# A thirty-pass recurrence: two products per half joined into one 256-column product, one square per slot, a loop body of four passes

**Profiler page.** One profiled execution on the slowest core, in us unless ns is written; L12 is line 12 of the kernel. 1 busy time (PEld: TensorE's weight loads), 2 busy tenths in 40 slices (PEclk: granted clock), 3 DMA queues, 4 the chain that ended last, 5 costly groups with the idle time before them and its releaser, 6 DMA issues.

```text
span 512.1 us, 10040 instructions
## 1 busy us (share of the span) xinstructions
PE 463.0 (90%) x3071; PEld 290.6 (57%) x3071; DVE 335.9 (66%) x890; ACT 340.5 (66%) x892; POOL 154.7 (30%) x160
## 2 busy tenths in 40 slices
PE   2999988888898889887899999999999988799996
PEld 1543325453352442532898999999999954455323
DVE  2656744372462652734699999999999948956664
ACT  1235663557548556575799999999999965026662
POOL 4710300300000000000477777777777722002000
PEclk9999999998999999999799999999999999988999
DMA  6329200000000000000000000000000000000651
GB/s 258 81 77 283 67 1 0 1 0 19 16 13 5 16 18 16 0 0 0 1 1 0 0 0 0 0 0 0 0 0 0 0 0 2 3 1 0 140 112 42
DMA packets 11826, 15.02 MB, mean 29 GB/s; under 512 B 3136, under 2 KB 10624, under 8 KB 11552
## 3 DMA queue, kind: packets, MB, share of 16 engines
q1 hardware_dynamic: 11152, 13.43, 9.4%
q10 hardware_dynamic: 144, 1.22, 0.6%
q0 software_dynamic: 512, 0.13, 0.3%
HBM read 14.12 MB, written 0.66 MB: 29 GB/s over the span
## 4 chain that ended last, share of the span: by engine, by line
issue 45%; PE 25%; POOL 21%; DVE 4%; ACT 3%; DMA 1%; POOLq 1%; ACTq 0%
PE ps L580 25%; POOL f_rstd_sb L562 18%; POOL ids L544 1%; DVE act_h L1276 1%; POOL wide L554 1%; ACT squares L1084 1%; DMA idx<-token_idx 1%; ACT logs L1089 1%; DVE space L1282 1%; DVE space L1276 1%; POOLq L561 1%; POOLq L559 0%; DMA ids<-id_table,idx 0%; DVE norm_tmp L1282 0%; ACT rstd L1093 0%
## 5 line engine op out<-in xcount | busy, mean ns | idle before, releaser
L562 POOL TENSOR_TENSOR f_rstd_sb<-f_sumsq,minus_half 128x4 f32<-128x4 f32 x120 | 120.8, 1007 | 199.5 <-DVE f_sumsq L1539 199.5
L580 PE MATMUL ps<-ct,space 128*128 128x128 f32 x496 | 92.6, 311 | 1.5 <-ACT space L1192 1.3
L1282 DVE SCALAR_TENSOR_TENSOR space<-ps,f_c_gain,space 128x128 f32<-128x128 f32 x240 | 73.1, 346 | 15.1 <-ACT space L1182 8.4
L580 PEld LDWEIGHTS ps<-ct,space 128*128 128x128 f32 x496 | 69.6, 191 | 13.8 <-ACT space L1192 7.2
L580 PE MATMUL ps<-f_w,space 128*128 128x128 f32 x480 | 74.4, 278 | 0.0
L1192 ACT ACTIVATE space<-space 128x128 f32<-128x128 f32 x240 | 67.8, 309 | 1.8 <-DVE space L1282 0.4
L580 PEld LDWEIGHTS ps<-f_w,space 128*128 128x128 f32 x480 | 64.3, 195 | 0.0
L1187 ACT ACTIVATE f_squares<-ps 128x128 f32<-128x128 f32 x240 | 62.5, 277 | 2.0 <-PE ps L580 1.6
L1182 ACT ACTIVATE space<-ps,f_c 128x256 f32<-128x256 f32 x120 | 55.3, 461 | 1.5 <-PE ps L580 1.2
L837 PE MATMUL ps<-ct,space 128*128 128x128 f32 x240 | 52.2, 300 | 1.2 <-DVE space L1276 1.2
L1539 DVE TENSOR_REDUCE f_sumsq<-f_squares 128x4 f32<-128x260 f32 x120 | 49.6, 414 | 2.0 <-ACT f_squares L1187 2.0
(11 more groups left out here) (248 smaller groups left out, 688.3 us busy)
## 6 DMA issues: line engine op xcount, KB each, us to landing
wide<-share_dram SPq DMA_DIRECT2D x12, 256.0 KB, 6.6
wide<-id_dram SPq DMA_DIRECT2D x3, 768.0 KB, 7.5
space<-id_dram SPq DMA_DIRECT2D x3, 768.0 KB, 7.0
ct<-consts ACTq DMA_DIRECT2D x1, 1192.0 KB, 6.0
wt<-weights SPq DMA_DIRECT2D x1, 1150.0 KB, 8.5
la<-layer_a SPq DMA_DIRECT2D x4, 225.5 KB, 2.6
lb<-layer_b SPq DMA_DIRECT2D x4, 194.5 KB, 2.4
space<-id_dram SPq DMA_DIRECT2D x3, 256.0 KB, 4.3
```

Of the source, the lines that this page charges most:

```text
L562: nc.gpsimd.tensor_tensor(f_rstd_sb[:, g, :], f_sumsq[:, g, :], minus_half[:, :], ALU.pow).then_inc(f_rstd, 1)
L580: return nc.tensor.matmul(o, l, r, start=start, stop=stop, **kw)
L1282: return V.scalar_tensor_tensor(out=o, in0=a, scalar=s, in1=b, op0=op0, op1=op1)
```

**Old kernel.**

- time, median of 3 runs: 514.24 us (509.29 to 515.03)
- the profiled execution's own time: 514.24 us
- its span in the profile: 512.1 us
- mean granted TensorE clock: 0.979
- TensorE busy: 463.0 us (90%)
- ScalarE busy: 340.5 us (66%)
- VectorE busy: 335.9 us (66%)
- GpSimd busy: 154.7 us (30%)
- 300 to 400 us, within the recurrence: TensorE, ScalarE, VectorE, GpSimd busy: 99.87, 98.92, 92.11, 73.17 us

**Computes.**

```python
def step(h, _):
    h = h + 0.01 * jnp.tanh(h)
    h = h * jax.nn.sigmoid(h)
    h = _layernorm(h, ln_w, ln_b)
    h = jnp.einsum('bsc,dc->bsd', h, W) + b
    return (h, None)
x, _ = jax.lax.scan(step, x, None, length=30)
```

**Patch.** Both right-hand matrices, the centring matrix and the folded weight, are put side by side into one tile `f_cw` of 256 columns, and each gated half is multiplied by it once, ahead of the transposes. The result of a group fills one PSUM bank: for each half, 128 centred and 128 mapped columns. One square of 256 columns waits for both halves. Two passes stand ahead of the loop, whose body is now four passes (16 slots), run seven times.

```diff
-        f_w = sb("f_w", [P, P])
+        f_cw = sb("f_cw", [P, 2 * P])
...
-        def centred(k):
-
-            return ps[:, k, 0:P]
+        def products(g):
+
+            return ps[:, (2, 3, 6, 7)[g], :].rearrange("p (k m w) -> p k m w", k=2, m=2)
+
+        def centred(g):
+
+            return products(g)[:, :, 0, :].rearrange("p k (h d) -> p k h d", h=HALVES)
 
         def mapped(g):
-            return ps[:, (2, 3, 6, 7)[g], 0:GC]
+
+            return products(g)[:, :, 1, :].rearrange("p k (h d) -> p k h d", h=HALVES)
...
+            def product(s, t, k):
+                pe.wait_ge(f_gate_ready, s * 2 + k + 1)
+                return mm(products(t)[:, k, :, :].rearrange("p m w -> p (m w)"), half_group(f_gate, t, k), f_cw[:, :])
+
             def slot(s, t, ending=False):
                 if not ending:
-
-                    for k in range(2):
-                        pe.wait_ge(f_gate_ready, s * 2 + k + 1)
-                        mm(centred(k), half_group(f_gate, t, k), C("center")).then_inc(f_centred, 1)
+                    product(s, t, 0)
+                    product(s, t, 1).then_inc(f_mapped, 1)
                 if runs(s, 2, ending, t):
...
                     last.then_inc(f_turned, 1)
-                if not ending:
-                    for k in range(2):
-                        last = mm(mapped(t)[:, k * P:(k + 1) * P], half_group(f_gate, t, k), f_w[:, :])
-                    last.then_inc(f_mapped, 1)
-
-            for t in range(NG):
-                slot(t, t)
-            with pe.Fori(1, ITERS) as i:
-                for t in range(NG):
-                    slot(i * NG + t, t)
+
+            for s in range(AHEAD * NG):
+                slot(s, s % NG)
+            with pe.Fori(0, (ITERS - AHEAD) // BODY) as i:
+                for r in range(BODY * NG):
+                    slot(i * (BODY * NG) + (AHEAD * NG + r), r % NG)
...
                 if runs(s, 1, ending, t):
                     g = (t - 1) % NG
-                    for k in range(2):
-                        act.wait_ge(f_centred, s * 2 + k - 1)
-                        A_(f_squares[:, 4 * g + 2 * k:4 * g + 2 * k + 2, 0:D], centred(k).rearrange("p (h d) -> p h d", h=HALVES),
-                           ACT.Square).then_inc(f_squared, 1)
+                    act.wait_ge(f_mapped, s)
+                    A_(f_squares[:, 4 * g:4 * g + 4, 0:D].rearrange("p (k h) d -> p k h d", k=2), centred(g),
+                       ACT.Square).then_inc(f_squared, 1)
```

More of the change, by code:

```diff
@@ L30 @@
 ITERS = 30
+AHEAD = 2
+BODY = 4
 E = 8
@@ L339, in build @@
         f_rstd = sem("f_rstd")
-        f_centred = sem("f_centred")
         f_mapped = sem("f_mapped")
@@ L557, in _, with power @@
             pool.wait_ge(pool_order, 2)
[L559 to L562, removed]
+            def power(s, g):
+                pool.wait_ge(f_summed, s + 1)
+                nc.gpsimd.tensor_tensor(f_rstd_sb[:, g, :], f_sumsq[:, g, :], minus_half[:, :], ALU.pow).then_inc(f_rstd, 1)
+            for s in range(AHEAD * NG):
+                power(s, s % NG)
+            with pool.Fori(0, (ITERS - AHEAD) // BODY) as i:
+                for r in range(BODY * NG):
+                    power(i * (BODY * NG) + (AHEAD * NG + r), r % NG)
             nc.gpsimd.memset(euler[:, :], math.e).then_inc(euler_set, 1)
@@ L1192, in slot @@
                         A_(half_group(f_gate, t, k), half_group(f_mid, t, k), ACT.Silu, scale=1.0 / NORM_GAIN).then_inc(f_gate_ready, 1)
[L1194 to L1198, removed]
+            for s in range(AHEAD * NG):
+                slot(s, s % NG)
+            with act.Fori(0, (ITERS - AHEAD) // BODY) as i:
+                for r in range(BODY * NG):
+                    slot(i * (BODY * NG) + (AHEAD * NG + r), r % NG)
             slot(ITERS * NG, 0, True)
@@ L1406, in _ @@
             dve.wait_ge(late_weights_in, 16)
-            order.did(TS(f_w[:, :], bank(4)[:, 0:P], NORM_GAIN * D ** 0.5, None, ALU.mult, ALU.bypass))
+            order.did(V.tensor_copy(f_cw[:, 0:P], C("center")))
+            order.did(TS(f_cw[:, P:2 * P], bank(4)[:, 0:P], NORM_GAIN * D ** 0.5, None, ALU.mult, ALU.bypass))
             order.did(TT(f_c[:, :], bank(4)[:, P:P + 1], W("ffn_b"), ALU.add))
@@ L1537, in slot @@
                     g = (t - 1) % NG
-                    dve.wait_ge(f_squared, s * 2)
+                    dve.wait_ge(f_squared, s)
                     V.tensor_reduce(f_sumsq[:, g, :], f_squares[:, 4 * g:4 * g + 4, :], AX.X, ALU.add).then_inc(f_summed, 1)
@@ L1544, in slot @@
                     TT(group(f_tok, g).rearrange("p (j h d) -> p j h d", j=2, h=HALVES),
-                       mapped(g).rearrange("p (j h d) -> p j h d", j=2, h=HALVES),
+                       mapped(g),
                        f_rstd_sb[:, g, :].rearrange("p (j h) -> p j h", j=2).unsqueeze(3).broadcast_to([P, 2, HALVES, D]), ALU.mult).then_inc(f_scaled, 1)
[L1548 to L1552, removed]
+            for s in range(AHEAD * NG):
+                slot(s, s % NG)
+            with dve.Fori(0, (ITERS - AHEAD) // BODY) as i:
+                for r in range(BODY * NG):
+                    slot(i * (BODY * NG) + (AHEAD * NG + r), r % NG)
             for t in range(2):
```

**Effect.** Change in run time: +10.3%.

The changed kernel takes 565.17 us (median of 4 runs, 564.23 to 566.02) against 511.91 us (median of 4 runs, 509.29 to 515.03). The ratio is 1.1033, 95% interval 1.0984 to 1.1083: slower by 10%. The profiled execution took 564.94 us, with a span of 563.0 us against 512.1 us, so 50.9 us more.

The account below looks back on a forecast made before the run. The prediction took the loop SiLU, both products, square, SiLU as the bound, about 1.9 us a slot: 120 x 0.55 = 66 us more, less 3 us for the branch, about 63 us, less a little; 575 us, range 556 to 590.

Parts of the forecast that it names:

- The ring: Per slot, ScalarE and TensorE: SiLU, both products, one square, next SiLU form a closed loop, period about 1.9 us, not 1.34.
- The products' length: TensorE, before the square: four 256-column passes end at most 0.45 us later than 322.42, taken as 0.35 to 0.4.
- The square's hold on ScalarE: ScalarE, between square and next SiLU: the one 256-wide square holds it 0.42 us, as the tanh does, in place of 0.45.
- The branch: At the loop's turn, tanh comes about 0.11 us later; thirty times, 3 us in all, now inside the square's wait.
- What the change was to save: Per slot: four weight loads and 0.05 us of ScalarE, all inside the square's wait for the products.
- The reading of a full engine: ScalarE before the change, per slot: tanh, two squares, two SiLUs in order, no idle time, period 1.34 us.
- The way to the other side: TensorE's products end well before modelled ends, ScalarE stays full: about 507 us; faster by over 1% given 0.05.

**Why the prediction was right.**

The forecast was 575 us, range 556 to 590; measured were 565.17 us. That is 53 us of growth (from 511.91 us), where 61 us were forecast (from the 514.24 us then known). Making the one square wait for all of TensorE's products is the main cause: the slot went from 1.38 to 1.80 us on average, and 0.42 us times 120 slots is 51 us.

**The ring.** The prediction said that each slot becomes a loop of SiLU, both products, one square, next SiLU, since ScalarE takes the square of the group before ahead of the SiLU of this group, and the square now needs all the products. This is the mechanism that was measured, and it is shown: in a kernel with all products ahead of the transposes, one square and the long loop body, letting the square wait for the centre products alone gave 513.40 us, and letting it wait for the folded weight's products too gave 570.11 us. TensorE does the same work in both. The slot of the first has 0.71 us of products before the square and lasts 1.38 us, that of the second 1.16 us and 1.83 us. Work that no one needs until the group's scaling, a slot after its square, was put between ScalarE's SiLU and the square that ScalarE takes ahead of its next SiLU.

**The products' length.** The prediction put it at 0.35 to 0.4 us more than the centre products' 0.75 us; measured, the products take 1.13 us, 0.38 us more. A 256-column pass takes 0.405 us on average, 0.13 us more than a pass of 128 with its 0.275 us (in the median 0.379 us, 0.10 us more), near the 0.11 us more that was interpolated. The square was forecast at about 1.5 us after the first SiLU's start, and came at 1.52 us.

**The square's hold on ScalarE.** This term was mis-sized. It was taken from the distance between tanh and first square before, 0.42 us (321.78 to 322.20); the next SiLU in fact starts 0.28 us after the wide square. So the slot is 1.80 us and not 1.9, and 0.1 us times 120 slots is 12 us, which covers the 10 us between the forecast and the measurement. The 0.42 us held more than the tanh itself: behind a turn of the loop the first square follows the tanh after 0.37 us (323.23 to 323.60), and at 322.20 it was not the tanh that let it go, as the prediction had it, for it starts 0.04 us after the modelled end of its own centre product at 322.16. A distance between two starts is an upper bound of what the first one costs.

**The branch.** That its cost would vanish inside the wait was right: in the changed kernel the tanh comes up to 0.03 us later behind a turn, but the SiLUs stay 1.80 to 1.81 us apart (318.87 to 320.68 across a turn), where the tanhs of the kernel before are 1.45 us apart once in four. Alone, the longer loop body gives 511.70 us, a ratio of 0.9952 (0.9909 to 0.9995), some 2 us.

**What the change was to save.** The prediction counted four weight loads and 0.05 us of ScalarE a slot. Both were saved, of ScalarE's busy time even 0.23 us a slot, but neither shortened the ring. From 300 to 400 us weight loads were busy 90.74 us before and 53.24 us after, ScalarE 98.92 and 63.33 us; at 1.38 and 1.80 us a slot that is 1.25 and 0.96 us of weight loads a slot, and 1.37 and 1.14 us of ScalarE. The Trainium skill, page "Perfetto Trace Analysis", section "Matmuls", holds that larger matmuls are more efficient where they are possible. This case's traces agree, but by little: four passes of 256 columns take 1.13 us where eight of 128 take 1.16 us.

**The reading of a full engine.** The prediction called ScalarE full before the change, with no idle time. Its records do fill its time, but it was already following other engines. These lines of the kernel before lie between the SiLU at 321.31 us and the next at 322.65 us:

```profile
322.27 0.35 DVE L1282 SCALAR_TENSOR_TENSOR space<-ps,f_c_gain,space 128x128 f32<-128x128 f32 x1
...
322.45 0.28 ACT L1187 ACTIVATE f_squares<-ps 128x128 f32<-128x128 f32 x1
```

The second square starts 0.03 us after the centre products' modelled end at 322.42, which closes the same ring: 0.36 us from the SiLU to the products, 0.75 us of products, 0.03 us, and 0.20 us to the next SiLU, together 1.34 us. The next SiLU also starts 0.03 us after the end, at 322.62, of VectorE's addition of state and tanh; SiLU, tanh, addition and next SiLU come to 1.34 us as well (0.47, 0.46 + 0.03, 0.35 + 0.03). Which of the two loops set the slot before, no run separates. That ScalarE's own work did not set it agrees with a run: with one square that waits for the centre products alone, which left ScalarE 0.24 us idle in a slot, the slot did not shrink but stood at 1.38 us, and the kernel took 513.40 us.

**The way to the other side.** The prediction's case for a faster kernel, about 507 us, was that the products might really end well before their modelled ends. In three kernels the square starts 0.03 or 0.04 us after the modelled end of the last product that it waits for, with 0.71, 1.13 and 1.16 us of products before it; so the modelled ends are near enough. The same page of the Trainium skill, section "Tensor Engine Instruction (MATMUL, LD_WEIGHTS)", warns that these ends are estimated and not observed; here the starts of ScalarE behind them bear them out.

**What to carry to other kernels.**

Before joining two products into one wider one, ask which consumer stands in program order ahead of the next producer: if it needs only a part, keep that part first and signal it by itself, since a saving on two busy engines is worth nothing when it lengthens the ring between them. Read the ring from the timeline, as start of producer to start of consumer to start of the next producer, and put the new lengths into it; busy shares do not show it. Where engines look full, check whether a ring of the same length lies beneath: here relieving ScalarE by 15 us of 100 gained nothing.

**What the runs showed that was not expected.**

A turn of the loop costs more with the longer body: 0.20 us between SiLU and tanh with 16 slots in the body, 0.11 us with four.

With one square of 256 columns that waits for the centre products alone, ScalarE is busy 83.65 us of 100 (300 to 400 us) where it was busy 98.92 us before, while the time, 513.40 us, stays within 0.33% of before: 15 us of freed engine time bought nothing.

The granted TensorE clock stayed at 1.00, the 2.4 GHz level, from 300 to 400 us although TensorE's busy time fell to 75% there, with a gap of 0.45 us in every slot.
